# Reordering TensorE and ScalarE around the second half of a down projection, in a fused attention and mixture-of-experts kernel

## The edit

It moves five things. In the front loop PE turns the next keys before the second half of `down`, the overflow and the slots, not after them. There ACT takes the second half of `down` and the overflow after the second `silu` and the first `split`. At the end of the front, PE turns the first pair's rows between the two halves of the last `down`, and DVE splits them before it takes the second half. A wait ahead of the first `gate_up_a` goes with it. In the final pass most of the overflow rows are loaded earlier, and those of the last two experts straight from on-chip memory. DVE clears `last_out` before its last weight split.

```diff
--- before.py
+++ after.py
@@ -396,10 +396,16 @@
             load_d_next(EXP - 1, 1)
 
 
-            sp.wait_ge(S["added"], 32 * EXP)
+            sp.wait_ge(S["added"], 32 * (EXP - 2))
             sp.wait_ge(S["last_zero"], 1)
             for t in range(NT):
-                sp.dma_start(last_out[t * EXP:(t + 1) * EXP, t, :], y_dram[LAST_ROW:DUMP_ROW, :]).then_inc(S["fin_last"], 16)
+                sp.dma_start(last_out[t * EXP:(t + 1) * EXP - 2, t, :], y_dram[LAST_ROW:DUMP_ROW - 2, :]).then_inc(S["fin_last"], 16)
+            for s in range(2):
+                sp.wait_ge(S["rows_done"], EXP - 1 + s)
+                for t in range(NT):
+                    n = (t + 1) * EXP - 2 + s
+                    sp.dma_start(last_out[n:n + 1, t, :], rows[1][(s + 1) * SB - 1:(s + 1) * SB, 2, :]).then_inc(S["fin_last"], 16)
+            sp.wait_ge(S["added"], 32 * EXP)
             for b in range(BATCH):
                 sp.dma_start(xall[:, NT * b:NT * (b + 1), :],
                              y_dram[b * SEQ:(b + 1) * SEQ, :].rearrange("(t p) d -> p t d", p=P)).then_inc(y_back[b], 16)
@@ -694,9 +700,6 @@
                     silu(i - 1, 0)
                 if not last:
                     evac_k(i + 1)
-                if has_two_before(i):
-                    take_y(i - 2, 1)
-                    overflow(i - 2)
                 if not some:
                     for k in range(DC):
                         shared_high(k)
@@ -704,6 +707,9 @@
                     for m in range(1, 5):
                         silu(i - 1, m)
                         split(i - 1, m - 1)
+                        if m == 1 and has_two_before(i):
+                            take_y(i - 2, 1)
+                            overflow(i - 2)
                 if any_yet(16 * i):
                     act.wait_ge(S["h_out"], 16 * i)
                 normalise(i, hx, rstd2, shift2, "rstd2_ready", "h_ready")
@@ -1308,9 +1314,9 @@
                 V.tensor_tensor(rows[of][at, 2, :], RB[at, :], row_low[at, :], ALU.add).then_inc(S["rows_done"], 1)
 
             take_y(BATCH - 1, 0)
-            take_y(BATCH - 1, 1)
             x_low(0, 0, 0)
             x_low(0, 0, 1)
+            take_y(BATCH - 1, 1)
             dve.wait_ge(S["y_half"], 16 * 4)
 
             def pair(q, s):
@@ -1347,8 +1353,8 @@
             hidden_a(EXP - 1, PAIRS - 1, 1, 1)
             hidden_low_first(PAIRS - 1)
             hidden_low_rest(PAIRS - 1)
+            V.memset(last_out, 0.0).then_inc(S["last_zero"], 1)
             wlod(EXP - 1, 1)
-            V.memset(last_out, 0.0).then_inc(S["last_zero"], 1)
             sum_rows(EXP - 2, 0, 1)
             sum_rows(EXP - 1, 1, 1)
 
@@ -1433,13 +1439,13 @@
                 if some:
                     up(j, 0)
                     up(j, 1)
+                if not last:
+                    pe.wait_ge(S["kn_ready"], i + 2)
+                    transpose_in(kn, "k_tr")
                 if has_two_before(i):
                     down(j - 1, 1)
                     overflow(j - 1)
                     slots(j - 1)
-                if not last:
-                    pe.wait_ge(S["kn_ready"], i + 2)
-                    transpose_in(kn, "k_tr")
                 if some:
                     up(j, 2)
                 pe.wait_ge(S["yT_ready"], i + 1)
@@ -1491,7 +1497,6 @@
             for m in range(4, 6):
                 up(j, m)
             down(j, 0)
-            down(j, 1)
 
 
 
@@ -1514,6 +1519,8 @@
             def gate_up_a(e, s, of):
                 if any_yet(e):
                     pe.wait_ge(S["hida_done"], e)
+                else:
+                    pe.wait_ge(S["y_last"], 2 * NT)
                 for q in range(2):
                     for k in range(DC):
                         for n, (half, w) in enumerate(((AHI, whi_gu), (AHI, wlo_gu), (ALO, whi_gu))):
@@ -1567,6 +1574,7 @@
             pe.wait_ge(S["tables_ready"], 1)
             bring_x(0, 0, 0)
             bring_x(0, 0, 1)
+            down(BATCH - 1, 1)
 
             def pair(q, s):
                 some, last = not (isinstance(q, int) and q == 0), is_last_pair(q)
@@ -1594,7 +1602,7 @@
             down_rows(EXP - 1, PAIRS - 1, 1)
 
 
-            pe.wait_ge(S["fin_last"], 16 * NT)
+            pe.wait_ge(S["fin_last"], 16 * 3 * NT)
             for n in range(BATCH * NT):
                 if n >= 8:
                     pe.wait_ge(S["fin_add"], n - 7)
```

## The computation

```python
# x, ctx: (8, 256, 512); all float32
x = x + wkv(layernorm(x), ctx)      # a scan over 256 tokens of exponentials of running maxima
h = layernorm(x)                    # 2048 tokens x 512
scores = softmax(h @ gate.T)        # 64 experts; 6 chosen per token, from 3 of 8 groups
...                                 # capacity of 192 slots per expert; the last slot takes the overflow
out = (silu(buf @ Wg.T) * (buf @ Wu.T)) @ Wd.T            # per expert, M = 352
shared = (silu(h @ Sg.T) * (h @ Su.T)) @ Sd.T             # M = 704
x = x + weighted_sum(out) + shared
```

## Baseline

| | before |
|---|---|
| time, median of 3 runs (lowest to highest) | 1133.78 us (1133.47 to 1134.12) |
| the profiled execution, its own time | 1132.72 us |
| its span | 1131.1 us |
| PE busy, share of the span | 1013.2 us, 90% |
| DVE busy | 901.7 us, 80% |
| ACT busy | 733.1 us, 65% |
| POOL busy | 550.6 us, 49% |
| front stage, one step in the chain of waits (table load of ACT at 189.87, 229.60, 269.47 us) | 39.7 and 39.9 us |
| indirect gathers, from issue to landing, least, median, most | 3.5, 4.3, 5.4 us |
| SP's two loads into `last_out` issued from 1105.56 us on, for | 1.15 us |
| SP's first load of the rows into `xall` issued at | 1106.76 us |
| DMA between 1110 and 1126 us | 383 to 409 GB/s |

### Its profile

How to read it: one execution, slowest core, us unless ns; L and a number is a source line. 1 busy time by engine, 2 the same in 40 slices (tenths; PEclk the granted TensorE clock), 3 DMA queues, 4 the chain that set the end, 5 groups by cost and what they waited for, 6 DMA issues and landing times.

```text
span 1131.1 us, 19552 instructions
## 1 busy us (share of the span) xinstructions
PE 1013.2 (90%) x6055; PEld 921.3 (81%) x6055; DVE 901.7 (80%) x1428; ACT 733.1 (65%) x1147; POOL 550.6 (49%) x623
## 2 busy tenths in 40 slices
PE   0478889889988799999999999999999999999955
PEld 0367787778777699999999999999999999999942
DVE  6889999999965568887887888788788878878733
ACT  2636556564643468877777787777778778877720
POOL 5544454544223325455455546554754655556340
PEclk9988898899899899999999999999999999999997
DMA  8113323222233769999999999999999999998638
GB/s 299 58 39 84 87 67 84 76 78 56 66 101 134 255 209 263 278 267 275 272 271 278 265 277 270 272 273 270 275 268 270 273 275 270 276 276 265 135 60 314
DMA packets 85052, 231.42 MB, mean 205 GB/s; under 512 B 11424, under 2 KB 11552, under 8 KB 84896
## 3 DMA queue, kind: packets, MB, share of 16 engines
q1 hardware_dynamic: 58688, 168.85, 44.9%
q0 software_dynamic: 26336, 62.23, 25.5%
HBM read 188.22 MB, written 39.67 MB: 201 GB/s over the span
## 4 chain that ended last, share of the span: by engine, by line
PE 68%; DVE 13%; issue 7%; POOL 5%; ACT 4%; DMA 1%; DVEq 0%; POOLq 0%; SPq 0%; ACTq 0%
PE bank L1520 22%; PE bank L1533 15%; PE bank L1562 11%; PE bank L1564 8%; PE bank L1510 2%; PE bank L1384 2%; POOL rstd L465 2%; DVE pp L1058 2%; PE bank L1601 1%; PE bank L1399 1%; PE bank L1542 1%; PE bank L1511 1%; POOL nmean L462 1%; DVE e2b L1061 1%; DVE d L1063 1%
## 5 line engine op out<-in xcount | busy, mean ns | idle before, releaser
L561 POOL DMA_INDIRECT y_rows<-rows,si x128 | 224.0, 1750 | 288.6 <-issue 192.2
L1520 PE MATMUL bank<-whi_gu,xp 128*128 128x352 f32 x1024 | 263.0, 329 | 0.0
L1192 DVE TENSOR_TENSOR wlo_gu<-raw_gu,whi_gu 128x1408 fp32r<-128x1408 f32 x126 | 203.8, 1618 | 31.4 <-ACT whi_gu L737 31.4
L1520 PEld LDWEIGHTS bank<-whi_gu,xp 128*128 128x128 f32 x1024 | 182.0, 190 | 0.0
L737 ACT ACTIVATE whi_gu<-raw_gu 128x1408 fp32r<-128x1408 f32 x126 | 170.2, 1377 | 0.8
L1533 PE MATMUL bank<-whi_gu,xp 128*128 128x352 f32 x512 | 165.6, 326 | 3.0 <-DVE xp L1270 3.0
L1520 PE MATMUL bank<-wlo_gu,xp 128*128 128x352 f32 x512 | 165.8, 324 | 0.0
L1533 PE MATMUL bank<-wlo_gu,xp 128*128 128x352 f32 x512 | 165.3, 324 | 0.0
L1562 PE MATMUL bank<-whi_d,hp 128*128 128x512 f32 (+1 forms) x384 | 155.8, 406 | 2.1 <-DVE rows L1308 2.1
L547 POOL DMA_INDIRECT xg<-hx_rows,gi x96 | 103.7, 1080 | 49.8 <-POOL gi L543 28.1
L1384 PE MATMUL bank<-hT_hi,sgu_hi 128*128 128x256 f32 x352 | 105.3, 299 | 11.0 <-DVE th L882 10.4
(11 more groups left out here) (220 smaller groups left out, 2506.0 us busy)
## 6 DMA issues: line engine op xcount, KB each, us to landing
raw_gu<-in_wgu SPq DMA_DIRECT2D x126, 704.0 KB, 5.6
raw_d<-in_wd SPq DMA_DIRECT2D x64, 512.0 KB, 4.3
raw_d<-in_wd SPq DMA_DIRECT2D x64, 192.0 KB, 5.4
xall<-in_x SPq DMA_DIRECT2D x8, 512.0 KB, 4.2
v<-in_ctxv SPq DMA_DIRECT2D x8, 512.0 KB, 3.7
xall<-in_ctxt POOLq DMA_DIRECT2D x8, 512.0 KB, 5.6
hx_rows<-kn SPq DMA_DIRECT2D x8, 512.0 KB, 2.8
y_rows<-xall SPq DMA_DIRECT2D x8, 512.0 KB, 3.7
```

What stands on the lines that cost most here:

```text
L561: pool.indirect_dma_start(out=y_dram[:, :], out_offset=bass.IndirectOffsetOnAxis(ap=si[s][h][:, :], axis=0), in_=from_rows, in_offset=None ...
L1192: V.tensor_tensor(wlo_gu[s][:, n * k:n * (k + 1), :], raw_of(e, s)[:, n * k:n * (k + 1), :], whi_gu[s][:, n * k:n * (k + 1), :].bitcast(F3 ...
L1520: r = mm(GA[:, q, 0:M], part_a(xp[of], P, k, s, half), w[s][:, k, q * M:(q + 1) * M], start=(k == 0 and n == 0), stop=(k == DC - 1 and n = ...
```

## Expected

A chain through DVE, POOL and ACT was taken to set the front loop's step. 7 - 1 - 1.3 gave about +5 us, and a third of 8 us for the clock led to 1141 us, between 1134.5 and 1149.

## On the chip

New time over old: 1.0074, so slower.

| | before | after |
|---|---|---|
| median, us | 1133.62 (1132.94 to 1134.12, 6 runs) | 1142.31 (1137.27 to 1144.60, 6 runs) |
| profiled execution, its span, us | 1132.72, 1131.1 | 1144.60, 1143.0 |
| mean granted clock of TensorE in the profile | 0.963 | 0.958 |

The changed kernel takes 1.0074 times as long, with a 95% interval of 1.0062 to 1.0087: 8.7 us more. Its runs also lie further apart, 7.3 us where those of before lie within 1.2 us, and the profiled execution is the slowest of the six. So its profile shows more loss than the median has.

What follows compares the result with a forecast made beforehand.

Steps and rivals of the forecast that it cites:

- The delay in a step: Front loop, steps 2 to 6: the attention result is turned 1.4 us later in each, 7 us lost.
- That nothing comes back: Front loop: the keys arrive sooner, but DVE wants them only later, so no time is regained.
- The clock: Front loop: each new 2.5 us wait may cost a step up to 1.7 us more, 8 in all; a third taken.
- The end of the front: Before the first expert product: the 2.98 us wait could go, but PE waits for the third gather; 1 us gained.
- The final pass: Last pass: loads of `xall` are issued 1.2 us sooner, with DMA full from there on; 1.3 us gained.

## Afterwards

### Why the prediction was right

**The main cause.** PE now turns the next keys ahead of the second down half, the overflow and the slots. The keys come late, from a chain through VectorE, GpSimd and ScalarE. The 5.6 us of PE work that used to start 2.6 us before the keys were ready now start only after them and their turning. That pushes back the turning of the attention result, which sets the step. With this one reordering alone the kernel took 1142.0 us, and with it alone put back 1134.1, against 1133.7 before and 1142.3 for the full change. Five steps of the front have the new order. From the turning of the attention result in step 1 to that in step 6 the trace has 197.79 us before and 208.73 after.

**The delay in a step: right.** I read from the timeline that the result would be turned 1.4 us later in each of five steps, 7 us in all, because PE had only 0.96 us of slack there. The steps with no new stretch at half clock went from 39.56 us on average to 40.94, which is 1.4 us, and five of these are 6.9 us. PE's wait for the keys was 3.1 us in most steps, not 2.5, but only the work behind the keys sets the step. I put this at 9.8 us (its parts, 5.6, 1.0 and 3.1, make 9.7); it took 9.4 us, as the third `up` part took 2.7. For the step I read it from, which had 39.87 us, that makes 1.1 us and not 1.4. That the size still came out is luck in part: three of the five old steps were shorter, 39.38 to 39.43 us, and so lost more.

**That nothing comes back: right.** The keys are turned earlier in PE's order, but the time from the turned attention result to the next normalised keys stayed what it was: 31.5 us before (196.01 to 227.54) and 31.5 after (204.33 to 235.81).

**The clock: right in kind, and its size uncertain from run to run.** I put about 3 us on the chance that the new idle time lowers the clock of some steps: up to 1.7 us in each of five, and a third of that. The third was a guess with no row behind it. In the profiled execution two of five steps ran the keys and some or most of the down half at a granted clock of 0.50, 1.2 GHz, after PE had stood idle, and took 2.6 and 1.5 us longer than the others, so one lost more than the 1.7 us I had as the most. With the idle time filled by unneeded products no step of the trace did, and the kernel took 1139.7 us in place of 1142.3; the two intervals just overlap, so the 2.6 us between them is a rough size. TensorE: Matmul & The Clock Gate (Trainium skill), Part 1 on the clock gate, says of a kernel's start that the activity monitor's window runs freely, so that the number of products at the low rate is, in its words, "run-variable". The traces here agree in kind for idle time inside a loop: the changed kernel had two slow steps, the one with only the new order had one, and the runs of the changed kernel spread over 7.3 us. That the whole spread comes from these steps is not shown; the runs of the four kernels of the experiments spread over 2.8 to 5.7 us.

**The end of the front: a step that missed.** I counted 1 us gained there, a wait of 3.0 us before the first expert product less the wait for the third gather. The second wait was sized too small. The gather landed when I had forecast it, and until then PE stood 3.7 us in the trace with this part alone changed, where before it stood 3.0 us at the product and 0.8 us ahead of the last down half: 0.1 us less. The half clock, left out of this term, moved with the wait: the turning and the down half took 1.5 us longer, and the expert product, spared its own slow start, got back 1.5 us. With this part alone changed the kernel took 1134.4 us, from 0.1 us less to 2.6 us more than before: the gain of 1 us is not there.

**The final pass: right, though no median shows it by itself.** I counted 1.3 us from issuing the loads sooner. The loads were issued 1.2 us sooner after the last scatter-add had landed, and from this landing to the end it is 23.8 to 24.0 us in the traces of three kernels with the new final pass and 25.4 to 25.6 us in those of three with the old one: 1.6 us gained. With only the loop's order put back, where this gain stays, the kernel was all the same not faster than before (1134.1 us, 0.9996 to 1.0015 times). Two losses in its trace stand against the gain. The last down rows but one took 5.0 us for 3.4, which also happened in the two traces with the old final pass and new order or new end of the front, so the final pass does not cause it; and five steps of the front took 0.6 us more. No run changed the final pass alone.

**The sum.** The forecast of 1141 us was 7 - 1 - 1.3 and 3 for the clock, and the measured change is 8.7 us. The parts as measured are 6 to 7 us for the order, some 2 to 3 for the clock, and near 0 for the rest together (with only the loop's order put back, between 0.5 us less and 1.7 us more than before). So the cause and most of the sum were right, one gain of 1 us did not come, and the size of the clock's term was a guess that came out.

### What to carry to other kernels

On an engine that works in order, a wait placed ahead of work that doesn't need it puts all that work behind the wait. Before moving something forward, look up when its input is ready, and what the engine did until then. Then add up the engine's work from that moment to the next result that others wait for, and compare it with the time that this result has taken from the same moment so far. Here 9.4 us of work stood behind the keys, and the attention result had been turned 8.3 us after them. If the moved work also makes TensorE idle, count the half clock too, and ask which instructions it will fall on.

### What the hardware showed that was not expected

The same idle time gave both clocks. In the kernel with only the loop's order changed, PE ran at half clock after 2.44 idle us in step 2, and at full clock after 3.14 idle us in steps 3 and 4. In the changed kernel, step 2 fell to half clock after 3.08 us and step 3 after 2.46, while steps 4 to 6 stayed at full clock after 3.14 to 3.17. A half-clock stretch cost 1.5 to 2.6 us where PE was on the chain. What decides between the two levels no run here shows. With the wait cut to 0.50 to 0.56 us all five steps stayed at full clock.
